# A decoder layer on one core: the upper fp16 halves of the second FFN matrix on GpSimd, and new orders on every engine

**Trace summary.** One profiled execution on the slowest core, in us unless ns is written; L12 is line 12 of the kernel. 1 busy time (PEld: TensorE's weight loads), 2 busy tenths in 40 slices (PEclk: granted clock), 3 DMA queues, 4 the chain that ended last, 5 costly groups with the idle time before them and its releaser, 6 DMA issues.

```text
span 181.2 us, 4052 instructions
## 1 busy us (share of the span) xinstructions
PE 165.4 (91%) x1446; PEld 118.1 (65%) x1446; DVE 135.0 (75%) x435; ACT 131.6 (73%) x310; POOL 71.5 (39%) x74
## 2 busy tenths in 40 slices
PE   6999798988898998999999999899999999999960
PEld 2566554756564564688778856677776777777860
DVE  0597958989797888848989778889969379261794
ACT  2679675436795797889897579767499969989800
POOL 5152030420222252033002435726756687788511
PEclk9999999999999999999999999999999999999997
DMA  3989940000000000000000000000000001100001
GB/s 94 288 253 337 332 117 0 0 4 0 0 4 0 2 0 0 4 2 0 0 4 0 2 0 4 0 0 4 0 5 0 2 5 30 31 0 4 0 0 58
DMA packets 11141, 7.17 MB, mean 40 GB/s; under 512 B 906, under 2 KB 10098, under 8 KB 11122
## 3 DMA queue, kind: packets, MB, share of 16 engines
q1 hardware_dynamic: 10162, 6.47, 12.4%
q10 hardware_dynamic: 960, 0.46, 0.9%
HBM read 6.40 MB, written 0.52 MB: 38 GB/s over the span
## 4 chain that ended last, share of the span: by engine, by line
PE 58%; DVE 10%; ACT 2%; POOL 2%; issue 2%; POOLq 0%; DVEq 0%; ACTq 0%
PE Y L1561 8%; PE H L1537 8%; PE H L1532 8%; PE H L1533 8%; PE Y L1563 6%; PE Y L1565 5%; PE Y L1564 5%; PE B L1344 2%; PE A L1489 1%; POOL rstd L586 1%; DVE bn L1004 1%; PE B L1446 1%; PE A L1446 1%; DVE peak_z L1119 1%; PE A L1478 1%
## 5 line engine op out<-in xcount | busy, mean ns | idle before, releaser
L808 ACT ACTIVATE hid<-H,b_T,w_in_scale 128x512 f32<-128x512 f32 x64 | 47.3, 773 | 10.8 <-PE H L1537 10.6
L631 POOL TENSOR_TENSOR wide<-hid,h_hi 128x512 f16<-128x512 f32 x35 | 43.0, 1247 | 26.3 <-DVE h_hi L1207 14.0
L1518 PE MATMUL Y<-idle 128*128 128x384 bf16 x173 | 32.8, 332 | 0.0
L1563 PE MATMUL Y<-w_hi,h_hi 128*128 128x128 f16 x176 | 30.7, 219 | 0.0
L1564 PE MATMUL Y<-w_lo,h_hi 128*128 128x128 f16 x176 | 30.7, 219 | 0.0
L1565 PE MATMUL Y<-w_hi,wide 128*128 128x128 f16 x176 | 30.7, 219 | 0.0
L1532 PE MATMUL H<-x_hi,w_hi 128*128 128x512 f16 x64 | 24.3, 379 | 1.1 <-ACT hid L808 0.7
L1537 PE MATMUL H<-x_lo,w_hi 128*128 128x512 f16 x64 | 24.3, 379 | 0.1
L1533 PE MATMUL H<-x_hi,w_lo 128*128 128x512 f16 x64 | 24.2, 379 | 0.0
L1518 PEld LDWEIGHTS Y<-idle 128*128 128x128 bf16 x173 | 17.3, 102 | 10.3 <-issue 1.4
L816 ACT ACTIVATE h_hi<-hid 128x512 f16<-128x512 f32 x32 | 18.4, 621 | 2.4 <-PE Y L1565 2.4
(11 more groups left out here) (292 smaller groups left out, 341.5 us busy)
## 6 DMA issues: line engine op xcount, KB each, us to landing
w_sb<-in_L_ffn_W SPq DMA_DIRECT2D x8, 512.0 KB, 7.7
xt<-in_x SPq DMA_DIRECT2D x2, 256.0 KB, 5.2
out<-acc SPq DMA_DIRECT2D x4, 128.0 KB, 1.8
wraw<-in_L_attn_w_gate SPq DMA_DIRECT2D x1, 320.0 KB, 5.2
ctx<-in_ctx ACTq DMA_DIRECT2D x1, 256.0 KB, 5.2
ctx<-in_ctx SPq DMA_DIRECT2D x1, 256.0 KB, 5.7
wraw<-in_L_attn_w_down SPq DMA_DIRECT2D x1, 176.0 KB, 4.8
norm_w<-in_L_attn_attn_norm_w ACTq DMA_DIRECT2D x1, 64.0 KB, 4.6
```

The source lines that it names most:

```text
L631: v.tensor_tensor(h_lo[:, n % 2, c, 0:cols], hid[:, n % 2, c, 0:cols], h_hi[:, n % 2, c, 0:cols], ALU.subtract).then_inc(h_lo_pool, 1)
L808: a.activation(hid[:, n % 2, c, 0:cols], H[c % HBANKS][:, 0:cols], ACT.Gelu, scale=w_in_scale[:, g, 0, l:l + 1], bias=b1_T[:, e * CHUNKS + ...
L1518: t_.matmul(warm, idle[:, 0:P], idle[:, 0:3 * P], start=True, stop=True)
L1563: t_.matmul(bank, h_hi[:, n % 2, c, cols], w_hi[1][:, e, rows], start=(c == 0), stop=False)
```

**Timings so far.**

- time, median: 183.47 us
- the profiled execution's own time: 183.05 us
- span of its records: 181.2 us
- busy: TensorE / VectorE / ScalarE / GpSimd: 165.4 / 135.0 / 131.6 / 71.5 us
- of TensorE's, products of zeros (L1518): 32.8 us, 173 products
- mean granted TensorE clock: 0.995

**Task.**

```python
x = _layernorm(x + _L0_attn_ref(x, ...), axis=-1)          # x: (4, 256, 128)
x = _layernorm(x + _L0_xattn_ref(x, ctx, ctx, ...), axis=-1)
x = _layernorm(x + _L0_ffn_ref(x, W1, b1, W2, b2, Wr, br), axis=-1)

def _L0_ffn_ref(x, W1, b1, W2, b2, Wr, br):                # W1: (8, 128, 512), W2: (8, 512, 128)
    xf = x.reshape(-1, D)
    logits = xf @ Wr + br
    topv, _ = lax.top_k(logits, TOPK)
    masked = jnp.where(logits >= topv[:, TOPK - 1:TOPK], logits, -jnp.inf)
    weights = jax.nn.softmax(masked, axis=-1)
    h = jax.nn.gelu(jnp.einsum('td,edh->eth', xf, W1) + b1[:, None, :], approximate=False)
    expert_out = jnp.einsum('eth,ehd->etd', h, W2) + b2[:, None, :]
    return jnp.einsum('etd,te->td', expert_out, weights).reshape(B, S, D)
```

**Change tried.** The four whigh stages of W2 leave ScalarE. GpSimd makes them with a product of the matrix and its scale, the scale broadcast along the columns. The four of W1 stay on ScalarE. The orders of all four engines are rewritten; the same stages are in them, except that the products of zeros are 160 instead of 173. The diff, cut to the orders up to the first FFN items and to the new function:

```diff
 ORDER = {
     "PE": """
-        warm:13 means:0 warm:14 means:1 turn_w:0 warm:13 means:2 warm:5 in_q:0 in_deq:0 turn_w:1 warm:1 if:0 warm:17
-        g:0 in_q:1 ctx:0 warm:1 o:0 ctx:1 warm:14 turn_w:2 in_deq:1 warm:3 out_q:0 turn_small warm:1 res:0 warm:3
-        if:1 vw:0 gram:0 warm:10 sum_w:0 vw:1 mlp_q:0 warm:2 gate0:0 warm:1 gate1:0 warm:5 gate2:0 warm:2 gate3:0
-        gram:1 warm:20 z_q0:0 z_q1:0 z_q2:0 z_q3:0 g:1 warm:2 down:0 sum_w:1 warm:23 x1:0 warm:2 scores:0 warm:1
-        turn:0 attend:0 o:1 warm:18 x2:0 warm:2 fc1:0:0 fc1:0:1 router:0 fc1:0:2 fc1:0:3 out_q:1 fc1:1:0 fc1:1:1
...
+        warm:13 means:0 warm:11 turn_w:0 means:1 warm:17 means:2 warm:5 in_q:0 in_deq:0 warm:2 if:0 turn_w:1 warm:1
+        ctx:0 g:0 warm:14 ctx:1 o:0 in_q:1 turn_w:2 in_deq:1 turn_small warm:1 out_q:0 warm:2 res:0 warm:3 vw:0 if:1
+        gram:0 warm:11 sum_w:0 vw:1 mlp_q:0 warm:2 gate0:0 gate1:0 warm:7 gate2:0 warm:2 gate3:0 gram:1 warm:20
+        z_q0:0 z_q1:0 z_q2:0 z_q3:0 warm:4 down:0 g:1 o:1 warm:19 x1:0 warm:2 scores:0 warm:1 turn:0 attend:0
+        warm:21 x2:0 warm:2 fc1:0:0 fc1:0:1 router:0 fc1:0:2 out_q:1 fc1:0:3 sum_w:1 fc1:1:0 res:1 fc1:1:1 fc2:0:0
...
     "ACT": """
-        in_u:0 round:0 turn_w:0 round:1 in_u:1 in_q:0 in_deq:0 round:2 sigmoids:0 turn_w:1 g:0 ctx:0 o:0 out_var:0
-        ctx:1 turn_w:2 out_q:0 turn_small in_deq:1 in_q:1 res:0 mlp_var:0 mlp_q:0 gate0:0 gate1:0 gate2:0 gate3:0
-        zsq0:0 zsq1:0 zsq2:0 zsq3:0 sigmoids:1 quant_z:0 z_q0:0 z_q1:0 z_q2:0 z_q3:0 g:1 whigh:0:0 whigh:0:1
-        whigh:1:0 whigh:1:1 x1:0 softmax:0 turn:0 gelu_table whigh:0:2 o:1 whigh:0:3 out_var:1 x2:0 x2_t:0 gelu:0:0
-        gelu:0:1 gelu:0:2 gelu:0:3 out_q:1 router:0 gelu:1:0 gelu:1:1 res:1 turn_gates:0 mlp_var:1 gelu:1:2 gelu:1:3
-        whigh:1:2 gelu:2:0 gelu:2:1 whigh:1:3 mlp_q:1 gate0:1 gate1:1 gelu:2:2 zsq0:1 gelu:2:3 gate2:1 zsq1:1
...
+        in_u:0 round:0 turn_w:0 round:1 in_u:1 round:2 in_q:0 in_deq:0 turn_w:1 sigmoids:0 g:0 ctx:0 o:0 out_var:0
+        ctx:1 turn_w:2 out_q:0 in_deq:1 in_q:1 turn_small res:0 mlp_var:0 sigmoids:1 mlp_q:0 gate0:0 gate1:0 gate2:0
+        gate3:0 zsq0:0 zsq1:0 zsq2:0 zsq3:0 quant_z:0 z_q0:0 z_q1:0 z_q2:0 z_q3:0 g:1 whigh:0:0 whigh:0:1 o:1 x1:0
+        softmax:0 turn:0 gelu_table out_var:1 x2:0 x2_t:0 gelu:0:0 gelu:0:1 gelu:0:2 out_q:1 gelu:0:3 gelu:1:0
+        router:0 gelu:1:1 res:1 mlp_var:1 gelu:1:2 gelu:1:3 turn_gates:0 gelu:2:0 gelu:2:1 mlp_q:1 gelu:2:2 gate0:1
+        whigh:0:2 gelu:2:3 gate1:1 gate2:1 whigh:0:3 zsq0:1 zsq1:1 gate3:1 gelu:3:0 gelu:3:1 zsq2:1 zsq3:1 gelu:3:2
...
     "DVE": """
-        means:0 in_u:0 mean_w:0 in_peak:0 in_var:0 means:1 round:0 mean_w:1 means:2 in_q:0 round:1 in_peak:1
-        mean_w:2 in_deq:0 in_var:1 if:0 in_q:1 swish:0 scan:0 gain:0 o:0 round:2 out_peak:0 out_var:0 out_q:0
-        key_masks res:0 mlp_peak:0 in_deq:1 mlp_var:0 if:1 gram:0 mlp_q:0 vw:0 total_w:0 vw:1 gate0:0 gate1:0
-        gate2:0 gate3:0 zsq2:0 zsq0:0 zsq3:0 zsq1:0 z_var:0 z_inv:0 quant_z:0 swish:1 gram:1 scale_w:0 down:0 x1:0
-        wlow:0:0 scan:1 total_w:1 scores:0 scale_w:1 wlow:0:1 gain:1 turn:0 ln2:0 o:1 x2:0 out_peak:1 out_var:1
-        x2_lo:0 out_q:1 router:0 wlow:0:2 weigh:0 res:1 mlp_peak:1 mlp_var:1 bias2:0 combine:0 mlp_q:1 wlow:1:0
...
+        in_u:0 means:0 in_peak:0 means:1 mean_w:0 in_var:0 round:0 mean_w:1 means:2 mean_w:2 in_q:0 round:1
+        in_peak:1 in_deq:0 round:2 in_var:1 if:0 in_q:1 swish:0 scan:0 gain:0 o:0 in_deq:1 out_peak:0 out_var:0
+        out_q:0 key_masks res:0 mlp_peak:0 vw:0 mlp_var:0 if:1 gram:0 mlp_q:0 total_w:0 vw:1 swish:1 gate0:0 gate1:0
+        gate2:0 zsq1:0 gate3:0 zsq2:0 zsq3:0 zsq0:0 z_var:0 z_inv:0 quant_z:0 scale_w:0 scan:1 down:0 x1:0 wlow:0:0
+        gain:1 scores:0 o:1 out_peak:1 turn:0 wlow:0:1 ln2:0 gram:1 x2:0 out_var:1 x2_lo:0 out_q:1 router:0 wlow:1:0
+        total_w:1 wlow:1:1 res:1 weigh:0 mlp_peak:1 mlp_var:1 mlp_q:1 bias2:0 scale_w:1 scale_gates:0 combine:0
...
     "Pool": """
-        in_var:0 in_u:1 in_var:1 gain:0 out_var:0 mlp_var:0 root_w:0 z_var:0 swish:1 down:0 root_w:1 gain:1 ln2:0
-        out_var:1 res:1 mlp_var:1 z_var:1 low:4:0 down:1 low:4:1 low:4:2 low:5:0 low:5:1 low:5:2 ln2:1 low:6:0
...
+        in_u:1 in_var:0 in_var:1 gain:0 out_var:0 mlp_var:0 swish:1 root_w:0 z_var:0 down:0 gain:1 whigh:1:0
+        whigh:1:1 ln2:0 out_var:1 root_w:1 res:1 mlp_var:1 whigh:1:2 whigh:1:3 z_var:1 down:1 low:4:0 low:4:1
...
                 pool.wait_ge(wtot_moved, g + 1)
                 v.tensor_tensor(flat(w_norm[:, g]), flat(w_total[:, g]), half[:], ALU.pow).then_inc(wnorm_ready, 1)
 
+            def split_high(m, n):
+
+                g, l = divmod(n, LOADS // NORM_GROUPS)
+                es = slice(n * WLOAD, (n + 1) * WLOAD)
+                pool.wait_ge(wup_ready, g + 1)
+                v.tensor_tensor(w_hi[m][:, es, :], w_sb[m][:, es, :],
+                                w_up[:, g, m, l:l + 1].unsqueeze(2).to_broadcast([P, WLOAD, HIDDEN]), ALU.mult).then_inc(w_hi_ready[m], 1)
+
             def hidden_low(n, c):
                 if lo_on_pool(n, c):
                     hi_wait(pool, n, c)
@@ -641,6 +649,8 @@
                     ab(*what[1:])
                 elif what[0] == "root_w":
                     weights_norm(*what[1:])
+                elif what[0] == "whigh":
+                    split_high(*what[1:])
                 elif what[0] == "low":
                     hidden_low(*what[1:])
                 elif what[0] == "final":
```

More of the change, by code:

```diff
@@ L142 @@
[L142 to L151, removed]
@@ L152 @@
-        fc2:13:1 fc1:15:1 fc2:13:2 fc2:13:3 fc1:15:2 fc1:15:3 fc2:14:0 fc2:14:1 fc2:14:2 fc2:14:3 fc2:15:0 fc2:15:1
-        fc2:15:2 fc2:15:3""",
-    "ACT": """
-        in_u:0 round:0 turn_w:0 round:1 in_u:1 in_q:0 in_deq:0 round:2 sigmoids:0 turn_w:1 g:0 ctx:0 o:0 out_var:0
-        ctx:1 turn_w:2 out_q:0 turn_small in_deq:1 in_q:1 res:0 mlp_var:0 mlp_q:0 gate0:0 gate1:0 gate2:0 gate3:0
-        zsq0:0 zsq1:0 zsq2:0 zsq3:0 sigmoids:1 quant_z:0 z_q0:0 z_q1:0 z_q2:0 z_q3:0 g:1 whigh:0:0 whigh:0:1
-        whigh:1:0 whigh:1:1 x1:0 softmax:0 turn:0 gelu_table whigh:0:2 o:1 whigh:0:3 out_var:1 x2:0 x2_t:0 gelu:0:0
-        gelu:0:1 gelu:0:2 gelu:0:3 out_q:1 router:0 gelu:1:0 gelu:1:1 res:1 turn_gates:0 mlp_var:1 gelu:1:2 gelu:1:3
-        whigh:1:2 gelu:2:0 gelu:2:1 whigh:1:3 mlp_q:1 gate0:1 gate1:1 gelu:2:2 zsq0:1 gelu:2:3 gate2:1 zsq1:1
[L161 to L169, removed]
@@ L170 @@
-    "DVE": """
-        means:0 in_u:0 mean_w:0 in_peak:0 in_var:0 means:1 round:0 mean_w:1 means:2 in_q:0 round:1 in_peak:1
-        mean_w:2 in_deq:0 in_var:1 if:0 in_q:1 swish:0 scan:0 gain:0 o:0 round:2 out_peak:0 out_var:0 out_q:0
-        key_masks res:0 mlp_peak:0 in_deq:1 mlp_var:0 if:1 gram:0 mlp_q:0 vw:0 total_w:0 vw:1 gate0:0 gate1:0
-        gate2:0 gate3:0 zsq2:0 zsq0:0 zsq3:0 zsq1:0 z_var:0 z_inv:0 quant_z:0 swish:1 gram:1 scale_w:0 down:0 x1:0
-        wlow:0:0 scan:1 total_w:1 scores:0 scale_w:1 wlow:0:1 gain:1 turn:0 ln2:0 o:1 x2:0 out_peak:1 out_var:1
-        x2_lo:0 out_q:1 router:0 wlow:0:2 weigh:0 res:1 mlp_peak:1 mlp_var:1 bias2:0 combine:0 mlp_q:1 wlow:1:0
[L177 to L182, removed]
@@ new lines @@
+        fc2:0:1 fc1:1:2 fc1:1:3 fc2:0:2 turn_gates:0 fc2:0:3 fc2:1:0 fc1:2:0 fc1:2:1 bias2:0 mlp_q:1 fc1:2:2 fc1:2:3
+        gate0:1 gate1:1 fc2:1:1 fc2:1:2 gate2:1 fc1:3:0 fc2:1:3 fc2:2:0 gate3:1 fc1:3:1 fc2:2:1 fc1:3:2 fc2:2:2
+        fc1:3:3 fc1:4:0 fc2:2:3 z_q0:1 z_q1:1 z_q2:1 z_q3:1 fc1:4:1 fc2:3:0 down:1 fc2:3:1 fc1:4:2 fc1:4:3 fc2:3:2
+        fc1:5:0 fc2:3:3 fc1:5:1 x1:1 fc1:5:2 fc1:5:3 scores:1 fc1:6:0 fc1:6:1 turn:1 fc2:4:0 attend:1 fc1:6:2
+        fc1:6:3 fc2:4:1 fc1:7:0 fc2:4:2 fc1:7:1 fc2:4:3 fc2:5:0 x2:1 fc1:7:2 fc1:7:3 fc2:5:1 fc1:8:0 fc1:8:1 fc2:5:2
@@ new lines @@
+        fc2:5:3 fc1:8:2 router:1 fc2:6:0 fc1:8:3 fc1:9:0 fc2:6:1 fc1:9:1 fc2:6:2 fc1:9:2 fc1:9:3 fc2:6:3 fc1:10:0
+        fc2:7:0 fc2:7:1 fc2:7:2 fc1:10:1 fc2:7:3 fc1:10:2 turn_gates:1 fc1:10:3 fc2:8:0 fc2:8:1 fc1:11:0 fc2:8:2
+        fc2:8:3 fc1:11:1 bias2:1 fc2:9:0 fc1:11:2 fc2:9:1 fc2:9:2 fc2:9:3 fc1:11:3 fc1:12:0 fc2:10:0 fc2:10:1
+        fc1:12:1 fc2:10:2 fc2:10:3 fc1:12:2 fc1:12:3 fc2:11:0 fc2:11:1 fc1:13:0 fc1:13:1 fc2:11:2 fc1:13:2 fc1:13:3
+        fc2:11:3 fc2:12:0 fc1:14:0 fc2:12:1 fc1:14:1 fc2:12:2 fc1:14:2 fc2:12:3 fc1:14:3 fc1:15:0 fc2:13:0 fc2:13:1
@@ new lines @@
+        fc1:15:1 fc2:13:2 fc2:13:3 fc1:15:2 fc1:15:3 fc2:14:0 fc2:14:1 fc2:14:2 fc2:14:3 fc2:15:0 fc2:15:1 fc2:15:2
+        fc2:15:3""",
+    "ACT": """
+        in_u:0 round:0 turn_w:0 round:1 in_u:1 round:2 in_q:0 in_deq:0 turn_w:1 sigmoids:0 g:0 ctx:0 o:0 out_var:0
[4 more added lines that the diff above has]
+        whigh:0:2 gelu:2:3 gate1:1 gate2:1 whigh:0:3 zsq0:1 zsq1:1 gate3:1 gelu:3:0 gelu:3:1 zsq2:1 zsq3:1 gelu:3:2
+        gelu:3:3 quant_z:1 z_q0:1 z_q1:1 z_q2:1 z_q3:1 gelu:4:0 gelu:4:1 gelu:4:2 gelu:4:3 gelu:5:0 gelu:5:1 x1:1
```

(27 more changed lines are left out.)

**Effect.** Run time went up by 1.4%.

The changed kernel takes 185.95 us (184.91 to 186.27) against 183.35 us: 1.0136 times the kernel before, 95% interval 1.0083 to 1.0189, so about 2.6 us slower. The profiled execution took 185.73 us, its span is 183.9 us instead of 181.2.

What follows compares the result with a forecast made beforehand. TensorE was taken to set the time from the first FFN product, about 70 us, so that its start counts. 1.35 - 0.2 - 0.6 - 0.3 made about 0.3 us later: 183.7 us, range 182.0 to 185.2.

Steps and rivals of the forecast that it cites:

- front: Up to the gates: second sum of weights 0.7 us later, first quantisation waiting for it; 1.0 to 1.7 us later, 0.2 back.
- middle: At the down projection's result: Gram product (0.69 us) and its reduction no longer ahead of it, 0.4 to 0.8 us earlier.
- FFN: From the first FFN product on: TensorE's small gaps may give 0.3 us.
- the move: Four W2 splits from ScalarE to GpSimd, two before the second layer norm's root, two where GpSimd idles: worth about nothing.
- the forecast 1.15: Start of the kernel: 1.35 us later through the new order, less 0.2 us back where the clip is gone.
- TensorE's work bounds the kernel from the first FFN product on: From about 70 us TensorE sets the time, busy 13.75 of 14 us to 84 us; ScalarE time saved there buys almost nothing.
- the wait for the last sum: First quantisation (12.24 us) waits for the second sum of weights, 0.7 us later after 17 idle products instead of 13.
- a late root of the layer norm: Strongest way to loss: late GpSimd products delay the second layer norm's root 2 us or more; with 1.7 us, 187.3 us.

**Why the prediction was wrong.**

The prediction was 183.7 us, 182.0 to 185.2; the changed kernel takes 185.95 us, 2.6 us more than before. Its sum had a front 1.0 to 1.7 us later with 0.2 us back, a middle 0.6 us earlier, an FFN 0.3 us shorter, and the move at nothing: together 0.25 us. In the profiled executions, whose spans differ by 2.70 us, the front (up to unit 0's residual, 30.52 and 31.87 us) cost 1.35 us, the MLP of unit 0 up to the attention's scores 0.20 us, the stretch from the scores to the first FFN product 0.60 us and the FFN 0.55 us. So the main cause of the loss is the front's new order, 1.35 of the 2.70 us, in two parts: the first quantisation waits for the last sum of weights (0.47 us of it left at the output's variance, 26.24 to 26.71 us), and TensorE is left idle for 2.89 us and then runs eight products at about half its clock, 1.91 us instead of 1.06 (the rest, 0.88 us, up to the residual). That the 1.35 us is close to the forecast 1.15 is luck: the prediction had only the first part, and 0.88 us come from the clock, which it put at nothing. What put the time outside the range are the terms behind the front: the gains of 0.6 us in the middle and 0.3 us in the FFN did not come, the FFN grew instead, and the move, put at nothing, cost as well. With the front's order of before, the dequantiser of unit 1 (the scales of its input) out of the chain, and the first two halves of W2 on ScalarE again, the kernel took 184.21 us, 1.74 us less.

- **That TensorE's work bounds the kernel from the first FFN product on, so that the start of that product counts: right.** It came at 72.28 us instead of 70.13, 2.15 us of the 2.70.
- **That the wait for the last sum delays the front by 1.0 to 1.7 us, with 0.2 us back: right that the quantisation waits, wrong in the size of one term.** With this piece of the order alone in the kernel before (17 zeros instead of 13 ahead of the sum, the quantisation behind it), the time rose by 1.15 us (183.38 to 184.53 us). In the changed kernel 0.67 us of it is left at the first gate input. The prediction had the last sum 0.7 us later for four more products of zeros; it left out that three are gone ahead of the second sum. In the profiled executions the last sum did not come later but earlier, 12.28 us instead of 12.47, and its weight load was released by VectorE's reduction of the gate weights, for whose landing VectorE had waited 1.03 us, and not by the zeros (those ended at 12.21 us):

```profile
10.85 0.95 DVE L876 TENSOR_REDUCE wabs<-wraw 128x1 f32<-128x768 f32 x1 [1.03 <-DMA wraw<-in_L_attn_w_gate]
...
12.28 0.30 PEld L1316 LDWEIGHTS Y<-wabs,ones 128*128 128x128 f32 x2 [0.46 <-DVE wabs L878]
```

  (All engines, changed kernel.) The sum of the kernel before, in TensorE's timeline:

```profile
12.47 0.28 PE L1306 MATMUL Y<-wabs,ones 128*128 128x2 f32 x2
```

  What costs is the place behind the sum: the quantisation starts 1.19 us later (12.24 to 13.43 us). Its transposes on TensorE start only 0.36 us later (13.42 to 13.78 us), since before they stood behind five zeros.
- **TensorE's clock in the front: missed.** The change has 13 products of zeros less, and in the place where 14 of them stood, TensorE now waits for the context's copy with nothing to do. The prediction counted zero products as delay only. With 14 of them put back there, the clock was 1.00, the eight products took 1.06 us and the stretch from the first gate input to the residual 14.12 us instead of 15.02. In whole times this run could not be told from the changed kernel (1.0106, 1.0052 to 1.0160, against 1.0083 to 1.0189). The clock is not lost in every execution: of the changed kernel's four, the one with a mean granted clock of 0.999 took 184.91 us, the others, at 0.983 to 0.989, 185.73 to 186.27 us.
- **That the middle gains 0.4 to 0.8 us without the Gram product ahead of the down projection: wrong.** From the quantised MLP input to the first scores it took 22.34 us before and 22.36 us after. The chain of waits showed VectorE's Gram product and its reduction there (they serve the scale of the fp16 weights), but TensorE's down products, started at 50.91 us for 0.86 us, ended at the same time:

```profile
50.91 0.86 PE L1431 MATMUL A<-down_T,qT_z 128*128 128x128 bf16 x12 [0.28 <-ACT qT_z L769]
```

  (TensorE's timeline of the kernel before; VectorE took up the result at 51.88 us.) Taking VectorE's work away bought an idle 1.26 us.
- **That the move itself is worth nothing: wrong.** The place of its first two products on GpSimd, 61.40 to 65.14 us, was as foreseen, with 1.87 us a product instead of the estimated 2.5. Not foreseen was that they hold up VectorE: w_lo, what the upper halves leave of the weights, took 2.45 us instead of 1.28, and from the scores to the lower part of the attention block's output (x2_lo) it was 11.49 us instead of 10.97. With these two halves on ScalarE, in an idle 2.08 us, w_lo took 1.25 us and that stretch 10.99 us. Beside the front's order of before, this lowered the time by 0.0035 of the kernel before, 0.64 us, which is not clear of the noise by itself. The prediction did name GpSimd's products as the way to a loss, but through a late root of the layer norm; the root started 0.08 us behind its operand, as before. In the old orders, behind that root, the same move cost 8.15 us (191.53 us).
- **That the FFN gains 0.3 us: wrong.** From its first product to the last item's it took 103.36 us, 0.55 us more, and 103.35 to 103.37 us in three further runs with these FFN orders; with the FFN orders of before it was 102.80 and 102.81 us. One gap of TensorE did shrink, the wait for ScalarE's hidden layer, from 0.68 us (at 115.18 us) to 0.23. But the waits of TensorE in the changed kernel from 69 us on name two that the kernel before does not have:

```profile
PE A L1435 <- DVE wide L1139: 0.3, 1, 0.3
PE A L1427 <- DVE wide L1124: 0.3, 1, 0.3
```

  Both are for the MLP of unit 1, and the wait ahead of the last item's product grew from 0.50 to 0.60 us. With these, TensorE's waits in the FFN are 1.45 us instead of 1.18, 0.27 of the 0.55 us; one sum of weights that moved into the FFN takes 0.14 us (an estimate from the starts of two products, 76.33 and 76.47 us). Ahead of the wait on L1124, at 94.12 us, VectorE works without a pause behind a w_lo that ran beside the other two of GpSimd's products and took 2.30 us:

```profile
88.13 3.75 POOL L631 TENSOR_TENSOR w_hi<-w_sb,w_up 128x1024 f16<-128x1024 f32 x2 [3.18 <-DVE w_up L935]
...
90.66 2.30 DVE L949 SCALAR_TENSOR_TENSOR w_lo<-w_sb,w_up,w_hi 128x1024 f16<-128x1024 f32 x1
```

  So the move may cost in the FFN as well. This pair stayed on GpSimd in all runs with these FFN orders, so no run separates it from the orders, and the cause of the 0.55 us stays open.

**What to carry to other kernels.**

Before taking products of zeros out of TensorE's order, look at what the engine will wait for in their place: the price can be the lower clock behind the idle time, paid by whatever comes next (here 0.90 us of a stretch). Before giving GpSimd an elementwise job because it is idle, list VectorE's instructions during that time; in these runs those with two operands in SBUF, and fp32 scalings from SBUF to SBUF, waited it out. And an instruction that the chain of waits names is worth removing only by what the second-latest operand leaves: read the end of the other engine's work beside it.

**What the runs showed of the hardware.**

In these runs GpSimd and VectorE held each other up for whole instructions, in both directions. Timelines of VectorE and GpSimd in the changed kernel:

```profile
76.90 1.27 DVE L949 SCALAR_TENSOR_TENSOR w_lo<-w_sb,w_up,w_hi 128x1024 f16<-128x1024 f32 x1
...
83.75 1.22 DVE L987 SCALAR_TENSOR_TENSOR step_mlp<-root_mlp,peakq_mlp 128x4 f32<-128x4 f32 x1 [1.12 <-POOL root_mlp L582]
...
77.06 1.98 POOL L624 TENSOR_TENSOR w_norm<-w_total,half 128x4 f32<-128x4 f32 x1 [4.44 <-DVE w_total L920]
...
83.69 1.27 POOL L614 TENSOR_TENSOR xt<-res,xt 128x512 f32<-128x512 f32 x1
```

A VectorE instruction on four columns, 0.15 us elsewhere, took 1.22 us beside a GpSimd sum that ended at 84.96 us, 0.01 us ahead of it; and GpSimd's root, 1.02 us elsewhere, took 1.98 us when it met a w_lo that ended at 78.17 us. VectorE's reductions (0.69 us at 63.09 us), and an instruction with one operand in PSUM (0.68 us at 62.37 us), ran at their usual times beside the products.

The Trainium skill's page "SBUF — State Buffer", section "Who interferes with whom", says that a VectorE instruction with two SBUF inputs contends with a GpSimd instruction that reads SBUF, that copy, cast and tensor_scalar can do so with one input in a two-port mode, and that the loser fully blocks. The traces agree: 2.45 us instead of 1.28 for the first kind (w_lo beside GpSimd's products), 4.27 instead of 1.12 for four tensor_scalar with the products put behind the layer norm's root in the old orders; in which mode those ran, no run here shows.

In the front, TensorE was busy 0.00 of 2.50 us, and the granted clock in the 3 us behind was 0.52, close to its lower level of 1.2 GHz out of 2.4; with 14 products of zeros in the idle time it was 1.00.
